# Moving one pair of chunks between the two lanes of a chain, with the order of the work found anew

## The edit

Pair 5 moves from the second lane to the first, where it is the sixth and last, and pair 6 moves from the first lane to the second, where it comes before pair 7. The assumed costs of a few stages are altered, and the places and the shakes are other numbers, so the order of the stages on all four engines is another one. No instruction's work is altered. Of `SHAKES` only the first line is shown; it had 34 numbers and has 57.

```diff
--- before.py
+++ after.py
@@ -143,7 +143,7 @@
 
 
 
-LANE_PAIRS = ((0, 1, 2, 3, 4, 6), (5, 7))
+LANE_PAIRS = ((0, 1, 2, 3, 4, 5), (6, 7))
 LANE_GAP = {2: 2, 3: 4}
 
 DVE_NORMS = ((0, 1), (1, 4))
@@ -172,20 +172,22 @@
 
 
 
-NORM_AT = dict(zip(NORMS, (-1055, -38, -1034, -1265, 691, 88, 182, 430, 1784)))
-ROUTE_AT = (-2145, -1197, -28, -390, -1138)
-BLOCKS_AT = ((-787, -182, 427, 1031), (309, 269, 235, 188), (315, 538, 750, 958), (-737, 7, 750, 1528), (-892, -533, -175, 184))
-CHAIN_AT = {0: (-40, -161, -331, -494), 1: (-144, 79, 432, 722), 2: (845, -9, -923, -1826),
-            3: (548, 608, 785, 931), 4: (-685, -301, 48, 395), 5: (-1753, -1966, -2235, -2347),
-            6: (1677, 1434, 1192, 951), 7: (1023, 566, 107, -351)}
-ATT_AT = (-439, 91, 485, 619, 790, 385, 789, 1018, 849, 1126, 860, 1088, 841, -835, 1485, 1656)
-OUT_AT = (-433, 90, 491, 669, 742, 410, 794, 1026, 852, 1132, 882, 1140, 847, -791, 1578, 1662)
-MIX_AT = {0: (-500, -396, 56, -797), 1: (-1152, 1101, 114, 2399)}
-POOL_AT = ((1091, -377, -1337, -927, -127), (356, 520, 663, -67), (-415, -731, -361, 111))
-SHAKES = (350219, 5545083, 6202360, 10431106, 10922084, 13962980, 16489141, 20607021, 21177189, 25017904, 27187710,
...
+NORM_AT = dict(zip(NORMS, (-1446, -220, -1144, -1785, 522, -81, 109, 212, 1578)))
+ROUTE_AT = (-2011, -1525, -36, -1012, -444)
+BLOCKS_AT = ((-717, 21, 664, 1046), (465, 54, 422, 314), (423, 616, 769, 1097), (-865, 431, 218, 2017), (-1157, -439, 39, 65))
+CHAIN_AT = {0: (-57, -277, 183, -169), 1: (-377, -300, 214, 617), 2: (494, 262, -926, -1679),
+            3: (659, 630, 863, 1058), 4: (-471, -863, 410, 350), 5: (-2379, -1975, -2168, -2720),
+            6: (1689, 1384, 1420, 1226), 7: (898, 299, 69, -438)}
+ATT_AT = (-436, 106, 255, 71, 643, 299, 835, 1474, 559, 886, 1710, 860, 900, -542, 1389, 1826)
+OUT_AT = (-118, 64, 562, 989, 1041, 494, 708, 1226, 1230, 1266, 1017, 1638, 809, -1081, 1374, 1574)
+MIX_AT = {0: (-658, -212, -279, -607), 1: (-1337, 1089, 304, 2449)}
+POOL_AT = ((1170, 146, -1192, -833, -170), (407, 1113, 497, 59), (-754, -669, -150, 212))
+SHAKES = (938376, 3662512, 5990698, 8287208, 11977462, 13260340, 17053541, 18304743, 21876212, 22707707, 26120796,
...
 
 
 class Plan:
@@ -360,7 +362,7 @@
             if own:
                 p.stage("DVE", "norm", ("again", layer, batch), 2.3, at + 0.2, rooted)
             else:
-                p.stage("POOL", "roots", ("again", layer, batch), 8.0, -98, rooted)
+                p.stage("POOL", "roots", ("again", layer, batch), 6.0, -98, rooted)
         for r, (of, chunks_r, _) in enumerate(ROUTES):
             if of == layer and chunks_r[-1] == chunks[-1]:
                 if r == 0:
@@ -392,7 +394,7 @@
         if r == 0:
             p.stage("PE", "prep", ("prep",), 4.3, at)
             p.stage("ACT", "prep", ("prep",), 1.5, at, ("PE", ("prep",)))
-            p.stage("PE", "prep", ("shape",), 4.8, at, (("ACT", ("prep",)), 5.0), ("DVE", ("means",)))
+            p.stage("PE", "prep", ("shape",), 8.0, at, (("ACT", ("prep",)), 5.0), ("DVE", ("means",)))
         p.stage("PE", "logits", ("ranks", r), 0.42, at + 1, ("DVE", ("route", r)))
         p.stage("ACT", "logits", ("exps", r), 0.55, at + 1, ("DVE", ("route", r)), table="exp")
 
@@ -409,7 +411,7 @@
             if ahead < CHUNKS:
                 need = (("ACT", ("xT", ahead)), ("ACT", ("attT", behind)), ("ACT", ("qkv", ahead, 0)),
                         ("ACT", ("qkv", ahead, 1)))[t]
-                p.stage("PE", "att", ("qkv", ahead, t), 0.5, at + 2 + t, need, ("DVE", ("shape",)), ("ACT", ("xT", ahead)),
+                p.stage("PE", "att", ("qkv", ahead, t), 0.65, at + 2 + t, need, ("DVE", ("shape",)), ("ACT", ("xT", ahead)),
                         ("DVE", ("hid", c, 1)))
                 p.stage("ACT", "att", ("qkv", ahead, t), 0.54, at + 2 + t, ("PE", ("qkv", ahead, t)),
                         ("DVE", ("out", behind, 3)))
@@ -485,7 +487,7 @@
         r, a = route_of(layer, c), POOL_AT[1 + layer]
         at = between(a[0:2], c, 8) if c < 8 else between(a[2:4], c - 8, 8)
         for t in range(TILES):
-            p.stage("POOL", "gather", ("gather", layer, c, t), 2.9, at,
+            p.stage("POOL", "gather", ("gather", layer, c, t), 2.6, at,
                     (("ACT", ("bs", SEG_BASE[r] + SEG_BLOCKS[r] - 1)), 2.5),
                     *([("DVE", ("mix", *MIX_ORDER[n - ROWS_RING]))] if n >= ROWS_RING else []))
     for layer, c in MIX_ORDER:
@@ -520,19 +522,19 @@
             chain("ACT", 0, u, 1.2, ("DVE", ("chain", pair, 0)), *[("DVE" if (1, b) in DVE_ROOTS else "POOL", ("again", 1, b)) for b in range(batch_of(1, 2 * pair + 1) + 1)],
                  
                   normed(1, c))
-            chain("PE", 1, u, 0.75, one("ACT", 0, u), ("DVE", ("chain", past, 22, u)))
-            chain("ACT", 1, u, 0.85, one("PE", 1, u))
-            chain("PE", 2, u, 3.4, one("ACT", 1, u))
+            chain("PE", 1, u, 0.6, one("ACT", 0, u), ("DVE", ("chain", past, 22, u)))
+            chain("ACT", 1, u, 0.65, one("PE", 1, u))
+            chain("PE", 2, u, 3.57, one("ACT", 1, u))
         own = pair in DVE_CHAINS
         p.stage("DVE", "chain%d" % lane, ("chain", pair, 3), 5.5 if own else 3.5, at(3), one("PE", 2, 0), one("PE", 2, 1))
         if not own:
             p.stage("POOL", "chain%d" % lane, ("chain", pair, 3), 6.0, -99, ("DVE", ("chain", pair, 3)))
         for u in range(2):
             chain("ACT", 4, u, 1.6, ("DVE" if own else "POOL", ("chain", pair, 3)))
-            chain("PE", 5, u, 0.85, one("ACT", 4, u))
+            chain("PE", 5, u, 0.6, one("ACT", 4, u))
             chain("ACT", 5, u, 0.65, one("PE", 5, u))
             for t in range(TILES):
-                chain("PE", 6 + t, u, 0.57, one("ACT", 5 + t, u))
+                chain("PE", 6 + t, u, 0.65, one("ACT", 5 + t, u))
                 chain("ACT", 6 + t, u, 0.54, one("PE", 6 + t, u))
             chain("PE", 10, u, 1.35, one("ACT", 9, u))
         for u in range(2):
```

More of the change, by code:

```diff
@@ L171, in route_of @@
     return next(r for r, route in enumerate(ROUTES) if route[0] == layer and c in route[1])
-NORM_AT = dict(zip(NORMS, (-1055, -38, -1034, -1265, 691, 88, 182, 430, 1784)))
-ROUTE_AT = (-2145, -1197, -28, -390, -1138)
-BLOCKS_AT = ((-787, -182, 427, 1031), (309, 269, 235, 188), (315, 538, 750, 958), (-737, 7, 750, 1528), (-892, -533, -175, 184))
-CHAIN_AT = {0: (-40, -161, -331, -494), 1: (-144, 79, 432, 722), 2: (845, -9, -923, -1826),
-            3: (548, 608, 785, 931), 4: (-685, -301, 48, 395), 5: (-1753, -1966, -2235, -2347),
-            6: (1677, 1434, 1192, 951), 7: (1023, 566, 107, -351)}
-ATT_AT = (-439, 91, 485, 619, 790, 385, 789, 1018, 849, 1126, 860, 1088, 841, -835, 1485, 1656)
-OUT_AT = (-433, 90, 491, 669, 742, 410, 794, 1026, 852, 1132, 882, 1140, 847, -791, 1578, 1662)
-MIX_AT = {0: (-500, -396, 56, -797), 1: (-1152, 1101, 114, 2399)}
-POOL_AT = ((1091, -377, -1337, -927, -127), (356, 520, 663, -67), (-415, -731, -361, 111))
-SHAKES = (350219, 5545083, 6202360, 10431106, 10922084, 13962980, 16489141, 20607021, 21177189, 25017904, 27187710,
-          30482014, 34164349, 41236016, 42819816, 45441005, 47840462, 49859807, 377161, 19058082, 33874531,
-          43369412, 62066171, 67894555, 79527566, 96458388, 101257302, 116865651, 135602005, 149420660, 160871534,
-          164965657, 203903380, 211719433)
+NORM_AT = dict(zip(NORMS, (-1446, -220, -1144, -1785, 522, -81, 109, 212, 1578)))
[9 more added lines that the diff above has]
+SHAKES = (938376, 3662512, 5990698, 8287208, 11977462, 13260340, 17053541, 18304743, 21876212, 22707707, 26120796,
[5 rows of a table added]
 class Plan:
```

## The computation

```python
xn = _layernorm(x)                                   # x: 32 sequences of 256 tokens
x = x + attention_over_heads(xn) + moe_8_experts_top2(xn) + shared_expert(xn)
xn = _layernorm(x)
x = x + mixer(xn) + moe_14_experts_top2(xn)

def mixer(x):                                        # "the chain", here and below
    x = x + conv(_ln(x, ln_conv))                    # causal, 4 taps, 4 groups
    h = _ln(x, ln_attn)
    q, k, v = h @ Wq.T + bq, h @ Wk.T + bk, h @ Wv.T + bv
    pooled_q = cumsum(q, axis=1) / scale             # scale = 1, 2, ... 256
    pooled_k = cumsum(pooled_q * k, axis=1) / scale
    x = x + pooled_k * v
    h = gelu(_ln(x, ln_boom) @ Wb.T + bb)            # 128 -> 512
    return x + h @ Wu.T + bu

def moe(x):                                          # of either layer
    w, experts = top2(softmax(x @ gate))
    return sum over the 2 experts of w * (activation(x @ w_in[e]) @ w_out[e])
```

## Where the time went without the edit

| what | value |
|---|---|
| median of 3 executions | 1206.47 us |
| the profiled execution, its own time | 1205.32 us |
| its span in the profile | 1203.5 us |
| PE busy, matmul | 1011.1 us (84%) |
| DVE busy | 1064.8 us (88%) |
| ACT busy | 651.2 us (54%) |
| POOL busy | 666.4 us (55%) |
| mean granted PE clock | 0.907 |

### Profiler output for the unedited kernel

How to read it: one execution, slowest core, us unless ns; L and a number is a source line. 1 busy time by engine, 2 the same in 40 slices (tenths; PEclk the granted TensorE clock), 3 DMA queues, 4 the chain that set the end, 5 groups by cost and what they waited for, 6 DMA issues and landing times.

```text
span 1203.5 us, 18537 instructions
## 1 busy us (share of the span) xinstructions
PE 1011.1 (84%) x5571; PEld 771.9 (64%) x5571; DVE 1064.8 (88%) x1959; ACT 651.2 (54%) x1518; POOL 666.4 (55%) x706
## 2 busy tenths in 40 slices
PE   4956449999988989898926697898799899999996
PEld 3544237877766867676615465767687678877863
DVE  5599999999998999999999999999999999654725
ACT  3252215445453655576513565776567777766663
POOL 2088888872087871042878887200286366777425
PEclk9656669999999999899957798999799999999999
DMA  9961116776657553132112113857285678766872
GB/s 330 314 178 42 37 60 199 233 205 178 196 155 212 139 141 88 45 89 64 44 46 83 41 44 103 238 147 225 70 272 151 178 233 257 225 193 194 251 200 75
DMA packets 179778, 185.77 MB, mean 154 GB/s; under 512 B 23231, under 2 KB 136895, under 8 KB 179551
## 3 DMA queue, kind: packets, MB, share of 16 engines
q1 hardware_dynamic: 118191, 127.62, 35.7%
q0 software_dynamic: 16384, 33.59, 9.5%
q10 hardware_dynamic: 45104, 23.37, 6.7%
HBM read 128.98 MB, written 59.19 MB: 156 GB/s over the span
## 4 chain that ended last, share of the span: by engine, by line
DVE 41%; PE 19%; issue 6%; ACT 2%; ACTq 0%; DVEq 0%
DVE att_work L1746 6%; DVE att_work L1720 5%; DVE att_work L1716 5%; DVE att_work L1737 5%; PE M L1195 3%; PE M L1163 3%; DVE x_all L1763 2%; DVE ch_stats L1802 1%; PE A L1314 1%; PE A L1289 1%; PE A L1319 1%; DVE stats L1568 1%; DVE act_b L1691 1%; DVE att_work L1725 1%; DVE xn_all L1763 1%
## 5 line engine op out<-in xcount | busy, mean ns | idle before, releaser
L1050 POOL DMA_INDIRECT rows<-ys,pos_u x256 | 282.2, 1102 | 200.8 <-issue 125.7
L1037 POOL DMA_INDIRECT xs<-xn_all,pos_u x256 | 328.3, 1283 | 111.0 <-issue 76.7
L1195 PE MATMUL M<-w_ring,act_b 128*128 128x128 f32 x1304 | 185.2, 286 | 5.2 <-ACT xbT L1378 3.8
L1163 PE MATMUL M<-xbT,w_ring 128*128 128x128 f32 (+1 forms) x992 | 174.4, 313 | 13.7 <-ACT xbT L1378 8.3
L1195 PEld LDWEIGHTS M<-w_ring,act_b 128*128 128x128 f32 x1304 | 163.9, 194 | 32.8 <-issue 16.8
L1163 PEld LDWEIGHTS M<-xbT,w_ring 128*128 128x128 f32 x992 | 141.2, 194 | 35.1 <-ACT xbT L1378 16.4
L1737 DVE TENSOR_TENSOR att_work<-att_work 128x2048 f32<-128x2048 f32 x64 | 144.9, 2284 | 0.0
L1716 DVE TENSOR_TENSOR att_work<-att_work 128x2048 f32<-128x2048 f32 x64 | 144.8, 2285 | 0.0
L1720 DVE TENSOR_REDUCE att_work<-att_work 128x256 f32<-128x2048 f32 x64 | 144.5, 2276 | 0.0
L1746 DVE TENSOR_REDUCE att_work<-att_work 128x128 f32<-128x2048 f32 x64 | 142.5, 2249 | 0.0
L1398 ACT COPY yb<-M 128x256 f32<-128x256 f32 x163 | 60.9, 373 | 119.0 <-PE M L1195 112.7
(11 more groups left out here) (307 smaller groups left out, 1953.7 us busy)
## 6 DMA issues: line engine op xcount, KB each, us to landing
w_ring<-packed SPq DMA_DIRECT2D x170, 289.0 KB
xb<-xs SPq DMA_DIRECT2D x163, 128.0 KB
ys<-yb ACTq DMA_DIRECT2D x163, 128.0 KB
w_ring<-wgu SPq DMA_DIRECT2D x78, 256.0 KB
xs<-rows SPq DMA_DIRECT2D x17, 640.0 KB, 9.0
w_ring<-wd SPq DMA_DIRECT2D x78, 128.0 KB
x_all<-x SPq DMA_DIRECT2D x8, 512.0 KB, 11.5
xs<-xn_all,pos_u POOLq DMA_INDIRECT x256, 2.2
```

The lines of the kernel that those rows point to most:

```text
L1037: pool.indirect_dma_start(xs[ROUTES[r][2]], bass.IndirectOffsetOnAxis(ap=pos_u[:, s, t:t + 1], axis=0), xn_all[:, t, :], None).then_inc(sc ...
L1050: pool.indirect_dma_start(rows[:, n % ROWS_RING, t, s, :], None, ys[r], bass.IndirectOffsetOnAxis(ap=pos_u[:, s, at:at + 1], axis=0))\
L1163: last = nc.tensor.matmul(M1[:, f * BT + s * n:f * BT + (s + 1) * n], weights(slot, layer, s)[:, f * P:(f + 1) * P], xbT[:, b % 2, s * n:( ...
L1195: last = nc.tensor.matmul(bank[:, t * D:(t + 1) * D], act_b[:, b % 2, f, t * P:(t + 1) * P], down[:, f * D:(f + 1) * D], start=(layer == 0 ...
```

## Forecast, written ahead of the run

The prediction took TensorE to bound the kernel from about 840 us on, and mostly VectorE before. Filled TensorE idle time of 6 + 4 = 10 us gave 1206.5 - 10 = 1196.5, say 1197 us, range 1180 to 1213 us.

## Measured

The edit hardly moved the run time (-0.36%).

| | before | after |
|---|---|---|
| median | 1207.74 us (20 executions) | 1203.28 us (20 executions) |
| ratio to before, 95% interval | | 0.9964 (0.9953 to 0.9976) |
| the profiled execution, its own time | 1205.32 us | 1204.4 us |
| its span | 1203.5 us | 1202.5 us |
| PE busy, DVE busy | 1011.1, 1064.8 us | 1014.7, 1065.3 us |

The kernel is 4.3 us faster (1207.74 x 0.0036; 2.9 to 5.7 us by the interval; the two medians lie 4.5 us apart). The two profiled executions are only 1 us apart, as that of before lies 2.4 us under its median and that of after 1.1 us above: differences of 1 to 3 us between two single traces are to be read with care here.

The account below looks back on a forecast made before the run.

Parts of the forecast that it names:

- which engine bounds: Whole kernel: TensorE bounds it from about 840 us on, and before that VectorE mostly does.
- The 6 us that the prediction counted there: TensorE from 840 to 960 us: of 9 and 4 us idle, 6 of these 13 us are filled and gained.
- The 4 us between 600 and 720 us: TensorE from 600 to 720 us: of 44 us idle, only 4 us are gained, as VectorE is full there.
- The second step that failed: pair 5: Chain, lane 0: pair 5 can start after pair 4, without waiting for attention's memory; only pairs 6 and 7 wait for attention's end.
- The way to the other side: At the end, pairs 6 and 7 in one lane idle TensorE 13 us more: about 1219 us; slower by over 1%: 0.12.

## Review

### Why the prediction was right or wrong

**The measured outcome and its cause.** The kernel got 4.3 us faster (ratio 0.9964, 0.9953 to 0.9976). The cause is the new order of the stages, and not the lane that a pair runs in: with only the two pairs exchanged between the lanes the ratio was 0.9999 (0.9986 to 1.0012), and with only the order exchanged 0.9968 (0.9957 to 0.9978). The order did two opposite things. From 720 us on it made the kernel 7.6 us faster (ratio 0.9937, 0.9913 to 0.9962, with the new order only there), and before 720 us it made it 3.5 us slower (ratio 1.0029, 1.0013 to 1.0046, with the new order only there). The sum, -4.1 us, agrees with what was measured.

In the traces both parts go by the moment at which VectorE, through with attention, begins the last normalization of layer 1: TensorE's last matmuls begin 197.8 to 198.2 us later in six of the eight kernels traced, and 196.2 us later in the other two. With the old order throughout and only the two pairs exchanged it began at 997.8 us, with the new order from 720 us on at 993.6 us (4.2 us sooner), with the new order only before 720 us at 1001.3 us (3.5 us later). The rest of the late gain, 3.2 us, is at the very end.

**Direction and size.** The prediction said 1197 us, 10 us faster, and held "within 1%" the likeliest outcome. The kernel stayed within 1%, faster by less than half of what was forecast; 1203.28 us lies inside the range of 1180 to 1213 us.

**The step that failed: which engine bounds.** The prediction had TensorE bound the kernel from about 840 us on, and so took the idle time of TensorE that the new order fills as the gain. VectorE still set the pace there: it was busy 55 and 59 of 60 us from 840 to 960 us in the kernel before, and came to the last normalization only at 995.8 us. TensorE's idle time fell by 5.6 us from 840 to 900 us (9.05 to 3.47 us) and not at all from 900 to 960 us (4.3 and 4.6 us). The 6 us that the prediction counted there were filled, but they were not gained: in the two traces VectorE began the last normalization 2.2 us later after the change (995.8 and 998.0 us), and TensorE's last matmuls began 2.1 us later (1193.9 and 1196.0 us). A shift of 2 us is within what traces of one order differ by (995.8 and 997.8 us for one sequence of instructions), but 5.6 us gained on the engine that bounds would show. That the place and the size of the filled time came true was no help to the time.

**The 4 us between 600 and 720 us.** VectorE was named as full there, and it still is (117.4 of 120 us). TensorE's idle time fell from 44.1 to 41.7 us, and the part before 720 us lost time all the same: what TensorE is idle while VectorE sets the pace should not have been in the sum.

**The second step that failed: pair 5.** The prediction let pair 5 start after pair 4, as it no longer waits for attention's memory. Lane 0 was not free sooner: pair 4's last large product runs from 960 to 980 us, and its last additions on VectorE end at 997.3 us, behind attention's last sums (991.9 us). Pair 5's first stage on VectorE followed at 1012.2 us, where the new order has it. The convolutions of two pairs still ran together from about 1018 to 1060 us, and the third at 1120 us. Before, pair 6 had done in lane 0 what pair 5 does there now; that it did not go ahead of pair 5 for it could be read from the trace of the kernel before, where the convolutions of both run around 1020 to 1040 us.

**What filled TensorE's idle time** was not pair 5 either. In the old order, with only the two pairs exchanged, TensorE is idle for 9.6 us from 840 to 900 us, and 6.4 us of it, in two waits, are blocks that waited for ScalarE, where silu, gelu and exp took turns in its queue with a table load of 1.28 us at each turn; the new order runs several blocks' gelu in a row there. The Trainium skill, "ScalarE: Activation LUTs", section "What ACT_TABLE_LOAD costs", gives about 1283 ns for the load itself, and the rows agree. It adds about 1380 ns of draining to every switch, and the rows do not show that: the load at 860.86 us began 0.02 us after the copy before it ended, and the exp began 0.01 us after the load. The Trainium skill, "ScalarE: Activation LUTs", section "Rules for kernel authors", says to group the functions by table set. The number of loads does not tell the two orders apart here: it is 61 before and 63 after over the whole kernel, and 5 and 6 from 840 to 900 us.

**What the prediction did not have.** First, 3.2 us at the very end: the mix of the last gathered rows now stands before the chain's last additions and runs under TensorE's last work, so that 6.4 us and not 9.6 us pass from TensorE's last matmuls to the end. Second, VectorE's own way to the last normalization. Late in the kernel the new order shortens it: between the last sums of attention's chunks 13 and 14 VectorE takes 59.6 us instead of 64.6 us, with 1.1 us idle instead of 4.7 us. Third, the loss before 720 us. An order found anew is another one everywhere, also where the old one was good. With the new order there VectorE, which sets the pace, idles 5.9 us from 420 to 600 us instead of 1.4 us. With the old order kept for the first 150 us only, the kernel took 1203.55 us (ratio 0.9981, 0.9966 to 0.9996), so the loss lies behind that. With the old order kept to 720 us it took 1199.02 us.

**The way to the other side** was that pairs 6 and 7 in one lane would leave TensorE idle at the end. It did not come about: TensorE is busy all 60 us from 1080 to 1140 us in both.

**What stays open.** The split of the late gain between the sooner last normalization (4.2 us) and the end (3.2 us) is read from traces, one for each kernel, and not from a run that changes one of them alone. Keeping the old order to 900 us lost all of the gain (ratio 1.0011, 0.9993 to 1.0028), but that kernel has a wait of its own of 9.5 us on VectorE where the two orders meet and began the last normalization 7.1 us later than the one with the new order from 720 us on, so it settles neither. Whether the turns on ScalarE also cause VectorE's two waits near 890 us (2.1 and 1.3 us, for matmuls on TensorE) was not tried. Nor was it tried which stages make VectorE's early idle time; one wait of 3.0 us for the chain's running mean is seen.

### What to carry to other kernels

When a change brings a structural edit and a new schedule together, ask first whether the edit alone alters any engine's sequence: here the exchange of two pairs left it as it was, and the time changed by nothing that shows. A schedule that is better as a whole may be worse in a part: look at the engine that sets the pace in each stage, and cut and join two orders at a point where little is in flight, which gave 1199.0 us here from parents of 1207.9 and 1203.3 us. Count idle time of an engine only in the stage that it bounds. To find where that stage begins, take a point that all later work hangs on, here the last normalization, and see in several traces whether the end follows it at a fixed distance, here 198 us. And look at what stands behind the last matmul.

### What the runs showed of the hardware

A switch of ScalarE's table costs the 1.28 us of the load and almost nothing else in these traces (0.02 us before it, 0.01 us behind it), also between a copy and an activation. In the kernel before, 58 of the 61 loads began 0.02 us after the instruction ahead of them ended. What a switch costs the engines behind it depends on who waits: two such turns in one place cost TensorE 6.4 us of waiting, as each delays also the copy that the next block needs. That waiting is not the kernel's time: with TensorE's idle time in that place 5.6 us shorter, its last matmuls began 2.1 us later in the two traces (before and after), as VectorE came 2.2 us later to the work that they hang on.
